# A quantised two-layer network at the end of a fused kernel: two chunks moved to VectorE, two groups' sum moved to DMA, another order of the last products

### What is the reference?

```python
def quant_act_uint8(x):
    s = max(max(x), EPS) / 255.0              # one scale for the whole tensor
    return clip(round(x / s), 0.0, 255.0) * s, s

def quant_linear(x, w, b):                    # w: 8 bits, one scale for each row
    xq, s_in = quant_act_uint8(x)
    wq, s_w = quant_weight_int8_perchannel(w)
    return einsum('btd,fd->btf', xq, wq) + round(b / (s_in * s_w)) * (s_in * s_w)

h = relu(quant_linear(y, w1, b1))             # 4096 tokens, 256 -> 1024
out = x + quant_linear(h, w2, b2)             # 1024 -> 256
```

### What was edited?

VectorE does chunks 0 and 4 of the first block wholly (scaling without a Relu, then the rounding whose maximum cuts off what is negative); both sums are held ones. ScalarE leaves them out, and its semaphore counts accordingly. The preparation of output scales and bias (`rs2`, `bq2`) moves three chunks later, to chunks 3 to 6. Six groups instead of four have x copied to the output and their sum added by DMA (`OUT_BY_DMA = 6`); for groups 4 and 5 VectorE adds the bias alone, and x with the bias is made for groups 6 and 7 only. In the last block the second group runs five chunks behind the first instead of one.

```diff
@@ -202,6 +202,20 @@
 
 
 MADE_AGAIN = [(i, chunk_at(i, j)) for i in range(len(BLOCKS)) for j in range(1, FC, 2)]
+
+
+WHOLLY_BY_DVE = ((0, 0), (0, 4))
+OUT_BY_DMA = 6
+
+
+def activated_upto(i, j):
+
+    return sum((a, b) not in WHOLLY_BY_DVE for a in range(i + 1) for b in range(FC) if (a, b) <= (i, j))
+
+
+def behind(i):
+
+    return 5 if i == len(BLOCKS) - 1 else 1
 
 
 def halves_upto(i):
@@ -1461,7 +1475,7 @@
                     pe.wait_ge(ia_held, copied_upto(len(SUM_UNITS) - 1))
                 elif c >= 2:
                     i, j = divmod(2 * (c - 1 if c >= 3 else 0) + 1, FC)
-                    pe.wait_ge(hb_h, FC * i + j + 1)
+                    pe.wait_ge(hb_h, activated_upto(i, j))
                 i, f = MADE_AGAIN[c]
                 for m, g in enumerate(BLOCKS[i]):
                     for k in range(DC):
@@ -1498,9 +1512,10 @@
                     if j % 2 and 2 <= c < len(MADE_AGAIN):
                         made_again(c)
                     output(i, j, 0)
-                    if j:
-                        output(i, j - 1, 1)
-                output(i, FC - 1, 1)
+                    if j >= behind(i):
+                        output(i, j - behind(i), 1)
+                for j in range(FC - behind(i), FC):
+                    output(i, j, 1)
 
         def ffn_act(act):
 
@@ -1543,6 +1558,8 @@
             for i in range(len(BLOCKS)):
                 for j in range(FC):
                     f = chunk_at(i, j)
+                    if (i, j) in WHOLLY_BY_DVE:
+                        continue
                     if is_held(i, f):
                         src = held_sum(i, f)
                     else:
@@ -1618,10 +1635,15 @@
             link(dve, dve.reciprocal(inv[:, 1:2], gmax[:, 1:2]))
             link(dve, dve.tensor_scalar(sc1[:], sc1[:], inv[:, 1:2], None, ALU.mult))
             dve.tensor_scalar(fb1[:], fb1[:], inv[:, 1:2], ROUND16, ALU.mult, ALU.add).then_inc(bq_ready, 1)
+            dve.wait_ge(bq_ready, 2)
 
             def hidden(i, j):
                 f = chunk_at(i, j)
-                dve.wait_ge(hb_h, FC * i + j + 1)
+                if (i, j) in WHOLLY_BY_DVE:
+                    link(dve, dve.tensor_scalar(V16[i % 2][:, f], held_sum(i, f), sc1[:, f:f + 1], fb1[:, f:f + 1],
+                                                ALU.mult, ALU.add))
+                else:
+                    dve.wait_ge(hb_h, activated_upto(i, j))
                 dve.tensor_scalar(V[i % 2][:, f], V16[i % 2][:, f], ROUND16, ROUND16, ALU.max, ALU.subtract)\
                    .then_inc(hb_qd, 1)
 
@@ -1631,7 +1653,7 @@
 
                 g, q = BLOCKS[i][h // 2], 2 * (h % 2)
                 xh = x1[:, GT * g + q:GT * g + q + 2]
-                return g, xh, xh if g < ADDED else late_out[:, g - ADDED, q:q + 2]
+                return g, xh, xh if g < OUT_BY_DMA else late_out[:, g - ADDED, q:q + 2]
 
             def scaled(i, h):
 
@@ -1645,33 +1667,32 @@
                 g, xh, th = place(i, h)
                 dve.wait_ge(ob_s, halves_upto(i) + h + 1)
                 other = xh
-                if g < ADDED:
+                if g < OUT_BY_DMA:
                     other = bq2.rearrange("p (a d) -> p a d", a=1).broadcast_to(wide)
                 else:
-                    dve.wait_ge(xb_ready, g - ADDED + 1)
+                    dve.wait_ge(xb_ready, g - OUT_BY_DMA + 1)
                 dve.tensor_tensor(th, th, other, ALU.add).then_inc(ob, 1)
 
             def x_with_bias(g):
 
                 xg_ = x1[:, GT * g:GT * g + GT]
-                dve.tensor_tensor(xg_, xg_, bq2.rearrange("p (a d) -> p a d", a=1).broadcast_to([P, GT, D]), ALU.add)                   .then_inc(xb_ready, 1)
+                dve.tensor_tensor(xg_, xg_, bq2.rearrange("p (a d) -> p a d", a=1).broadcast_to([P, GT, D]), ALU.add)\
+                   .then_inc(xb_ready, 1)
 
             for f in range(FC):
                 hidden(0, f)
-                if f == 0:
+                if f == 3:
                     dve.wait_ge(wt_cp, 5)
                     link(dve, dve.tensor_scalar(rs2, rs2, gmax[:, 1:2], None, ALU.mult))
-                elif f == 1:
+                elif f == 4:
                     link(dve, dve.reciprocal(vs[:, 0, 0:D], rs2))
-                elif f == 2:
+                elif f == 5:
                     dve.wait_ge(bq2_in, 16)
                     link(dve, dve.tensor_tensor(bq2, bq2, vs[:, 0, 0:D], ALU.mult))
-                elif f == 3:
+                elif f == 6:
                     link(dve, dve.tensor_scalar(bq2, bq2, MAGIC, MAGIC, ALU.add, ALU.subtract))
                     link(dve, dve.tensor_tensor(bq2, bq2, rs2, ALU.mult))
-                elif f in (5, 6):
-                    x_with_bias(ADDED + f - 5)
-            dve.wait_ge(x_out, 16 * ADDED)
+            dve.wait_ge(x_out, 16 * OUT_BY_DMA)
             for i in range(1, len(BLOCKS)):
                 for j in range(FC):
                     hidden(i, j)
@@ -1681,7 +1702,7 @@
                     elif j < 6:
                         added(i - 1, j - 2)
                     elif i < 3 and j == 6:
-                        x_with_bias(ADDED + 1 + i)
+                        x_with_bias(OUT_BY_DMA - 1 + i)
             for h in range(HALVES):
                 scaled(len(BLOCKS) - 1, h)
                 added(len(BLOCKS) - 1, h)
@@ -1722,13 +1743,13 @@
                 pool.wait_ge(yq_T, TRANSPOSE_ORDER.index(b) + 1)
                 pool.tensor_tensor(dT[:, :, m * GN:(m + 1) * GN], yqT[:, :, b * GN:(b + 1) * GN],
                                    yqT[:, :, a * GN:(a + 1) * GN], ALU.subtract).then_inc(diff_ready, 1)
-            pool.wait_ge(x_out, 16 * ADDED)
-            for i in range(2):
+            pool.wait_ge(x_out, 16 * OUT_BY_DMA)
+            for i in range(OUT_BY_DMA // 2):
                 for m, g in enumerate(BLOCKS[i]):
                     pool.wait_ge(ob, halves_upto(i) + 2 * m + 2)
                     pool.dma_start(out[:, GT * g:GT * g + GT], x1[:, GT * g:GT * g + GT], accum_op=ALU.add)\
                         .then_inc(out_done, 16)
-            pool.wait_ge(out_done, 16 * ADDED)
+            pool.wait_ge(out_done, 16 * OUT_BY_DMA)
 
 
         def slot_tiles(eng, tile):
@@ -2200,16 +2221,16 @@
                     sp.wait_ge(combined, g - ROUTED_BUFS + 1)
                 src = mresults_d[2 * GN * g:2 * GN * (g + 1)].rearrange("(q p k) d -> p q (k d)", p=P, k=2)
                 sp.dma_start(routed[b].rearrange("p q k d -> p q (k d)"), src).then_inc(routed_in[b], 16)
-            for g in range(ADDED):
+            for g in range(OUT_BY_DMA):
                 sp.dma_start(out[:, GT * g:GT * g + GT],
                              results_d[GN * g:GN * (g + 1)].rearrange("(q p) d -> p q d", p=P)).then_inc(x_out, 16)
-            sp.wait_ge(x_out, 16 * ADDED)
-            for i in range(2, len(BLOCKS)):
+            sp.wait_ge(x_out, 16 * OUT_BY_DMA)
+            for i in range(OUT_BY_DMA // 2, len(BLOCKS)):
                 for h in range(HALVES):
                     g, q = BLOCKS[i][h // 2], 2 * (h % 2)
                     sp.wait_ge(ob, halves_upto(i) + h + 1)
                     sp.dma_start(out[:, GT * g + q:GT * g + q + 2], late_out[:, g - ADDED, q:q + 2]).then_inc(last_out, 16)
-            sp.wait_ge(last_out, 32 * (GROUPS - ADDED))
+            sp.wait_ge(last_out, 32 * (GROUPS - OUT_BY_DMA))
 
         @block.gpsimd
         def _(pool):
```

### Where does the old version spend its time?

The page is one execution under the profiler, slowest core; times in us unless marked ns, Lnnn a source line. Parts: engine busy times, 40 slices in busy tenths (PEclk is TensorE's granted clock), DMA queues, the critical chain, the costliest instruction groups (busy, mean ns, idle before and its releaser), DMA issues.

```text
span 1102.6 us, 29587 instructions
## 1 busy us (share of the span) xinstructions
PE 955.7 (87%) x9674; PEld 752.0 (68%) x9675; DVE 769.3 (70%) x2784; ACT 539.0 (49%) x1737; POOL 373.0 (34%) x414
## 2 busy tenths in 40 slices
PE   6777777777777699999999999997788999997887
PEld 5566566665666588888888888886455666664355
DVE  5676777777677676889665565654674588878877
ACT  4555555555555524333343333434743566535775
POOL 1001121211112356752443342332377667721100
PEclk9999999999999999999999999999889999998999
DMA  8322232323323445964743444434635768674014
GB/s 225 110 84 77 87 107 79 109 86 87 107 78 99 123 87 94 200 128 88 150 62 60 70 57 66 65 64 77 225 108 181 183 165 204 179 255 151 1 29 125
DMA packets 136266, 124.91 MB, mean 113 GB/s; under 512 B 80161, under 2 KB 115746, under 8 KB 135938
## 3 DMA queue, kind: packets, MB, share of 16 engines
q1 hardware_dynamic: 115010, 83.36, 30.1%
q0 software_dynamic: 21120, 39.77, 15.8%
HBM read 62.88 MB, written 56.87 MB: 109 GB/s over the span
## 4 chain that ended last, share of the span: by engine, by line
PE 64%; DVE 14%; ACT 12%; issue 5%; DMA 4%; SPq 0%; POOL 0%; DVEq 0%; ACTq 0%; POOLq 0%
PE ps L1776 17%; PE ps L1786 16%; PE ps L875 9%; PE ps L2419 8%; DVE ps L2346 6%; PE ps L2424 5%; ACT work L2270 4%; ACT ps L2265 4%; PE ps L1485 2%; PE ps L2389 2%; DMA stage<-in_w2T 1%; PE ps L2397 1%; PE ps L1468 1%; DVE imax L1607 1%; DMA stage<-mresults 1%
## 5 line engine op out<-in xcount | busy, mean ns | idle before, releaser
L1805 ACT ACTIVATE lane<-ps,b_now 128x256 f32<-128x256 f32 (+1 forms) x312 | 141.0, 455 | 239.4 <-PE ps L1776 223.9
L1776 PE MATMUL ps<-lane,W 128*128 128x256 f16 (+1 forms) x1872 | 197.6, 264 | 1.6 <-issue 1.1
L1786 PE MATMUL ps<-W,lane 128*128 x1704 | 193.1, 273 | 0.8 <-DVE lane L1884 0.4
L1776 PEld LDWEIGHTS ps<-lane,W 128*128 x1872 | 170.7, 98 | 24.5 <-issue 4.2
L1786 PEld LDWEIGHTS ps<-W,lane 128*128 128x128 f16 x1704 | 165.2, 98 | 22.6 <-issue 2.0
L1966 POOL DMA_INDIRECT results<-lane,dest x71 | 113.4, 1598 | 193.0 <-DVE lane L1870 137.1
L2419 PE MATMUL ps<-work 128*128 128x16 f16 x2048 | 98.9, 177 | 87.4 <-ACT work L2270 86.7
L2419 PEld LDWEIGHTS ps<-work 128*128 128x128 f16 x2048 | 76.2, 107 | 139.3 <-ACT work L2270 137.9
L1884 DVE TENSOR_TENSOR lane<-lane 128x256 f16<-128x256 f32 (+1 forms) x312 | 125.7, 403 | 10.8
L1936 POOL DMA_INDIRECT rows<-work,slot_of x64 | 63.2, 988 | 156.6 <-DVE ps L2346 152.6
L1882 DVE CAST lane<-lane 128x256 f16<-128x256 f32 (+1 forms) x312 | 92.5, 297 | 20.2 <-ACT lane L1805 19.9
(11 more groups left out here) (307 smaller groups left out, 1539.3 us busy)
## 6 DMA issues: line engine op xcount, KB each, us to landing
stage<-in_w1T SPq DMA_DIRECT2D x16, 512.0 KB, 3.9
stage<-in_w2T SPq DMA_DIRECT2D x16, 512.0 KB, 4.1
b_now<-in_b SPq DMA_DIRECT2D x39, 128.0 KB, 2.9
W<-mrows SPq DMA_DIRECT2D x16, 260.0 KB
work<-in_zT SPq DMA_DIRECT2D x32, 128.0 KB, 2.2
results<-in_xn SPq DMA_DIRECT2D x32, 128.0 KB
W<-results SPq DMA_DIRECT2D x16, 256.0 KB, 4.0
W<-mresults SPq DMA_DIRECT2D x4, 1024.0 KB, 8.6
```

Of the source, the lines that this page charges most:

```text
L1776: last = pe.matmul(ps[:, f % 4, 0:wide], of_e(W1[:, bass.ds(e, 1), a, k, f * P:(f + 1) * P]), xrows[:, b, k], start=(i == 0 and k == 0), s ...
L1786: last = pe.matmul(ps[:, 4 + q, 0:D], hid[:, a, f, q * P:(q + 1) * P], of_e(W2[:, bass.ds(e, 1), b, f]), start=(i == 0 and f == 0), stop=( ...
L1805: act.activation(v4[:, f % 4, 0:wide], ps[:, f % 4, 0:wide], ACT.Relu, bias=b1_now[:, p, f:f + 1], scale=A_SCALE / W_SCALE).then_inc(l1_v, 1)
```

### What were the times without the change?

| What | us |
|---|---|
| Median of 3 runs (1103.81 to 1104.95) | 1103.94 |
| The profiled execution: time, span | 1104.4, 1102.6 |
| The span: busy TensorE, VectorE, ScalarE, GpSimd | 955.7, 769.3, 539.0, 373.0 |
| 1060 to 1070 us of the span: busy TensorE, VectorE, ScalarE | 10.00, 8.90, 8.74 |
| 990 to 1000 us: what the DMA moves | 385 GB/s |
| Chain of waits: load of `stage` from `mresults`, from 990.46 us | 9.66 |
| Copies of x to the output: issue to landing, 4 of 512 KB, first at 990.86 us | 9.5 |
| Additions by DMA: issue to landing, 4 of 512 KB | 5.5 |
| Last stores: issue to landing, 8 of 256 KB | 2.0 |

### What did the forecast say?

The prediction took pass 2 as bound by TensorE, so that only its two ends count: 1103.9 - 1.8 (start) - 1.0 (end) = 1101.1 us, between 1099.7 and 1102.7 us.

### Faster or slower?

The kernel needs nearly the same time, 0.21% more.

The changed kernel takes 1105.97 us (median of 11 runs, 1104.27 to 1107.83), the kernel before 1103.94 us (11 runs); the ratio is 1.0021, 95% interval 1.0013 to 1.0030, which is 1.4 to 3.3 us slower. The profiled execution took 1106.58 us, with a span of 1104.7 us.

A forecast was written before the change was run, and what follows sets the result against it.

The forecast's parts named there:

- lie off the path: End of pass 2: two added copies and DMA additions cost nothing; each addition lands 5.5 us after issue, before last stores.
- The start: Pass 2's start: with ScalarE relieved of two chunks, chunk five's products start at 1058.8 instead of 1060.59 us, gaining 1.8 us.
- The end: Last products of pass 2: first half ready 1 us earlier, four halves still taking 5.4 us on VectorE; gain 1.0 us.
- The strongest way to the other side: Added copies share DMA engines with last mresults load, 2.7 us; end gaining nothing: 1104.8 us; slower by over 0.2%: 0.04.

### Why was the prediction wrong?

It forecast 1101.1 us, faster, and the kernel takes 1105.97 us where the kernel before takes 1103.94 us. The main cause is GpSimd's drain at the end of the program: it takes 8.32 us and begins only when GpSimd's wait for its last addition by DMA is over, at 1096.1 us of the span. It ends at 1104.4 us, 5.4 us after SyncE, which holds the last stores, had drained at 1099.0 us. Before the change the same drain, 8.81 us long, ran from 1087.6 us on and was hidden. The test that shows it with every DMA left as it was: when GpSimd of the kernel before was only made to leave after VectorE's last addition, the drain ran from 1097.9 to 1106.7 us and the time rose from 1103.04 us (the kernel before, measured again beside it) to 1109.17 us.

- **The step that failed: that the additions by DMA for groups 4 and 5 "lie off the path", because each lands before the last stores.** They do land earlier, and it was not enough. The last one is issued at 1089.74 us, GpSimd goes on at 1095.9 us, and SyncE has its last store at about 1098.9 us. What was left out, a term put at nothing, is GpSimd's drain of 8.32 us behind the landing. With six groups added by DMA and nothing else changed, the kernel took 1106.97 us against 1103.04 us. With four groups as before and the rest of the change kept, it took 1100.19 us. With all of the change and only GpSimd's wait for its additions moved to SyncE, it took 1100.9 us. The trace of the kernel before already held the term: its drain of 8.8 us ended only 5.9 us ahead of SyncE's, and two more groups let it begin 9.4 us later (45.8 instead of 36.4 us behind ScalarE's first chunk of pass 2).
- **The start, a gain of 1.8 us from two chunks on VectorE: right.** The products of the first block's chunk five began 7.64 us after ScalarE's first chunk, 9.40 us before: 1.76 us. The sum of VectorE's own operations was what bounded it, the reciprocal of 1.75 us among them.
- **The end, a gain of 1.0 us from the new order of the last products: mechanism right, size 0.7 us.** VectorE's last addition ends 2.46 us earlier, of which the start gives 1.76 us. As forecast, TensorE cannot use all of the new order: in the last block its weight loads wait 0.3 to 0.7 us at a time for VectorE's and ScalarE's chunks, and from 1084.6 to 1088.2 us the chain of waits runs through ScalarE.
- **The strongest way to the other side, that the two added copies of x slow the last load of the second mixture's results: did not happen.** That load landed 9.7 us after its issue before and 9.4 us after. From its issue to the maximum behind it took 12.28 us before (990.46 to 1002.74 us) and 12.03 us after (989.51 to 1001.54 us). The time did end on the other side, but by another way than the one named.

Counted from ScalarE's first chunk of pass 2: 51.4 us before, minus 2.46 us for the work itself, plus 5.4 us of drain beyond SyncE's, gives 54.3 us; the trace has 54.4 us. The medians differ by 2.0 us and not by these 3.0: ahead of pass 2 the profiled execution is 0.85 us shorter than before, and that is not explained.

Two places of the Trainium skill bear on this. The page "VectorE: DVE Perf Modes", section "The DRAIN you can't avoid", gives the drains that the runtime puts before and behind a program as about 12 ns on all five engines. The drains here stand under lines of the kernel and need not be those. At its opening they are of that size on four engines (7 to 10 ns), with 0.17 us on GpSimd; at its close on SyncE alone (7 ns), with 0.73 us on VectorE, 1.24 us on ScalarE, 1.5 to 2.2 us on TensorE's queue and 8.3 to 11.4 us on GpSimd. For a drain that closes the program the measurement decides. The page "DMA: Bandwidth & Descriptors", section "SWDGE vs HWDGE vs iDMA", ties accumulating DMAs to GpSimd. The traces have all of them on GpSimd's queue; no run here tries another.

### What carries over to other kernels?

An engine still has to leave the program when its work is done: here GpSimd's last issue took 0.86 us and its leaving 8.3 us. Before late work is handed to GpSimd, read its drain under the line that closes the program, and add it behind the last thing that GpSimd waits for; if the sum passes the last store, let another engine do the waiting or keep the late work elsewhere. Here the first gave 1100.9 us, with a drain that still ended 1.8 us behind SyncE's, and the second, with four groups by DMA, 1100.19 us. A chain of waits that ends well before the span does is the sign to look there.

### What did the hardware show that was not expected?

GpSimd's drain at the close of the program took 8.32 us in the two kernels that waited on GpSimd for six groups' additions by DMA, and 8.81 us in the three with four groups'. It took 11.37 us where six were issued and GpSimd did not wait, so that it began beside the last issue. At the opening of the program it took 0.17 us. It was 8.81 us with the last addition issued 5.7 us ahead of it (the kernel before) as well as 18.5 us ahead of it (the same kernel with GpSimd made to leave late). What sets these lengths stays open. The wait view can name a releaser that was long done: the barrier's wait of 5.6 us was put down to TensorE, and it was GpSimd that came last.
